# Norms for the bound of the exponents: one full-width matmul per 512 columns, or column strips and a short spreading matmul

## What was changed

The 96 rounds of square, full-width matmul and maximum become 32 groups. A group takes the squares of both query halves of a head (and, for 14 heads and the first two groups, of two key ranges), each into a slot of its own. Two or four matmuls with 32 weight columns of ones write them into the column strips of one bank; one maximum over the bank leaves each strip's value on its 32 partitions; one VectorE operation multiplies that column by a mask of 1/32 per strip (128x4, bf16), and a matmul of ones with these four columns puts each strip's value on all partitions. One or two small maxima combine the two values of a kind. In a head the squares are issued in units 1 and 2 (3 and 4 for the keys), the strips in unit 6, and the short matmul and the bound in unit 8. Before, the squares were in units 1 and 11 (6 and 14 for keys) and the norm matmuls in 6 and 13 (8 and 16).

```diff
--- before.py
+++ after.py
@@ -127,6 +127,7 @@
         self.TMP = at("TMP", 2048, F32, M)
         self.QT = at("QT", 3072, BF16, M)
         self.QSQ = at("QSQ", 1024, BF16, M + 6144)
+        self.QSK = at("QSK", 1024, BF16, M + 14336)
         self.RSTD = at("RSTD", 1024, F32, M + 8192)
         self.MEAN = at("MEAN", 512, F32, M + 12288)
         self.RSO = at("RSO", 512, F32, M + 14336)
@@ -205,6 +206,9 @@
         self.ones_f = DVE.do(lambda e: e.memset(self.ONF[:], 1.0))
         DVE.do(lambda e: e.memset(self.st(0), EPS))
         self.eps = DVE.do(lambda e: e.memset(self.st(1), 1.0))
+        clear = DVE.do(lambda e: e.memset(self.st(8, 4), 0.0))
+        for i in range(4):
+            self.masks = DVE.do(lambda e, i=i: e.memset(self.ST[32 * i:32 * i + 32, 8 + i:9 + i], 1.0 / 32), clear)
 
     def phase_a(self):
         PE, ACT, DVE, POOL = self.PE, self.ACT, self.DVE, self.POOL
@@ -437,33 +441,48 @@
             self.free[banks[half]] = (ev,)
             self.q_ev[h, half] = ev
 
-    def square(self, src, *after):
-
-        sl = self.qsq_n % 2
-        self.qsq_n += 1
-        tok = self.ACT.do(lambda e: e.activation(out=self.QSQ[:, 512 * sl:512 * (sl + 1)], in_=src, func=AF.Square),
-                          self.qsq_used[sl], self.lat, *after)
-        return sl, tok
-
-    def norm(self, sq, b, col):
-
-        sl, sq_tok = sq
-        tok = self.PE.do(lambda e: e.matmul(out=self.bk(b), lhsT=self.ONE[:], rhs=self.QSQ[:, 512 * sl:512 * (sl + 1)],
-                                            start=True, stop=True), sq_tok, *self.free[b])
-        self.qsq_used[sl] = tok
-        got = self.DVE.do(lambda e: e.reduce_max(out=self.st(col), in_=self.bk(b), axis=AX.X), tok, self.bound_done)
+    def sq_place(self, slot):
+        return (self.QSQ if slot < 2 else self.QSK)[:, 512 * (slot % 2):512 * (slot % 2) + 512]
+
+    def square(self, slot, src, *after):
+
+        self.sq_tok[slot] = self.ACT.do(lambda e: e.activation(out=self.sq_place(slot), in_=src, func=AF.Square),
+                                        self.qsq_used[slot], self.lat, *after)
+
+    def norms(self, n, b):
+
+        PE, DVE = self.PE, self.DVE
+        ps, off = self.PP[b // 2], 512 * (b % 2)
+        for i in range(n):
+            tok = PE.do(lambda e, i=i: e.matmul(out=ps[32 * i:32 * i + 32, off:off + 512], lhsT=self.ONE[:, 0:32],
+                                                rhs=self.sq_place(i), start=True, stop=True),
+                        self.sq_tok[i], *self.free[b], tell=(i == n - 1))
+        for i in range(n):
+            self.qsq_used[i] = tok
+        got = DVE.do(lambda e: e.reduce_max(out=self.ST[0:32 * n, 22:23], in_=ps[0:32 * n, off:off + 512], axis=AX.X),
+                     tok, self.diag)
+        self.free[b] = (got,)
+        self.diag = DVE.do(lambda e: e.tensor_tensor(out=self.ST[:, 12:14].bitcast(BF16), in0=AP(self.ST, 22, [[208, 128], [0, 4]]),
+                                                     in1=self.st(8, 4), op=ALU.mult), got, self.masks, self.diag_used)
+
+    def largest(self, b, q_col, k_col=None):
+
+        PE, DVE = self.PE, self.DVE
+        tok = self.diag_used = PE.do(lambda e: e.matmul(out=self.bk(b, 0, 4), lhsT=self.ONE[:], rhs=self.ST[:, 12:14].bitcast(BF16),
+                                                        start=True, stop=True), self.diag, *self.free[b])
+        got = DVE.do(lambda e: e.reduce_max(out=self.st(q_col), in_=self.bk(b, 0, 2), axis=AX.X), tok, self.bound_done)
+        if k_col is not None:
+            got = DVE.do(lambda e: e.reduce_max(out=self.st(k_col), in_=self.bk(b, 2, 2), axis=AX.X), tok, self.kmax)
         self.free[b] = (got,)
         return got
 
     def key_max(self, g, tok):
-        c = 8 + 4 * (g % 2)
-        self.kmax = self.DVE.do(lambda e: e.reduce_max(out=self.st(20 + g % 2), in_=self.st(c, 4), axis=AX.X), tok)
-
-    def bound(self, h, tok):
-
-        q, b = 200 + 2 * (h % 3), 24 + h % 3
-        a = self.DVE.do(lambda e: e.scalar_tensor_tensor(out=self.st(28), in0=self.st(q), scalar=self.st(q + 1),
-                                                         in1=self.st(20 + (h // 4) % 2), op0=ALU.max, op1=ALU.mult),
+        self.kmax = self.DVE.do(lambda e: e.tensor_tensor(out=self.st(20 + g % 2), in0=self.st(14), in1=self.st(15), op=ALU.max), tok)
+
+    def bound(self, h, q_col, tok):
+
+        b = 24 + h % 3
+        a = self.DVE.do(lambda e: e.tensor_tensor(out=self.st(28), in0=self.st(q_col), in1=self.st(20 + (h // 4) % 2), op=ALU.mult),
                         tok, self.kmax, self.bound_done)
         a = self.DVE.do(lambda e: e.tensor_scalar(out=self.ST[:, 29:30].bitcast(I32), in0=self.ST[:, 28:29].bitcast(I32),
                                                   scalar1=0.5, scalar2=float(0x1FBD1DF5), op0=ALU.mult, op1=ALU.add), a)
@@ -525,21 +544,21 @@
         for g in range(8):
             for pr in range(4):
                 key_tile(g, pr)
-        rounds = [("q", 0, 0), ("q", 0, 1), ("q", 1, 0), ("q", 1, 1), ("k", 0, 0), ("k", 0, 1), ("k", 0, 2), ("k", 0, 3)]
-        pend = {}
         for kc in range(16):
-            if kc in pend:
-                kind, n, r, sq = pend[kc]
-                tok = self.norm(sq, 4 + kc % 2, 200 + 2 * n + r if kind == "q" else 8 + r)
-            if 1 <= kc <= 8:
-                kind, n, r = rounds[kc - 1]
-                pend[kc + 2] = (kind, n, r, self.square(self.q_src(n, r), self.q_ev[n, r]) if kind == "q"
-                                else self.square(self.k_src(n, r), self.k_tok[n, r]))
+            n, r = kc // 4, kc % 4
+            if n < 2 and r < 2:
+                self.square(r, self.q_src(n, r), self.q_ev[n, r])
+            elif n < 2:
+                self.square(r, self.k_src(0, 2 * n + r - 2), self.k_tok[0, 2 * n + r - 2])
             for vh in range(2):
                 end = value_tile(kc, vh)
-        self.key_max(0, tok)
-        self.bound(0, self.kmax)
-        self.bound(1, self.kmax)
+            if kc in (4, 8):
+                self.norms(4, 4 + kc // 8)
+            if kc in (6, 10):
+                got = self.largest(4 + kc // 10, 16 + kc // 10, 14 + kc // 10)
+        self.key_max(0, got)
+        self.bound(0, 16, self.kmax)
+        self.bound(1, 17, self.kmax)
         for _ in range(4):
             self.next_unit(end)
         for t in self.owed:
@@ -554,7 +573,8 @@
         PE, ACT, DVE = self.PE, self.ACT, self.DVE
         self.q_ev, self.q_used, self.bound_tok, self.exp_tok = {}, {}, {}, {}
         self.k_tok, self.v_tok, self.owed = {}, {}, []
-        self.qsq_n, self.qsq_used, self.bound_done = 0, [None, None], None
+        self.sq_tok, self.qsq_used, self.bound_done = {}, [None] * 4, None
+        self.diag = self.diag_used = self.kmax = None
         for h, banks in ((0, (4, 5)), (1, (2, 3))):
             for n in range(64):
                 self.q_mm(h, n, banks)
@@ -646,7 +666,6 @@
             self.free[7] = (at_tok[h, n],)
 
         self.turn, self.turned = turn, turned
-        sq = {}
         for J in range(32 * NU + 2):
             h, u = divmod(J, NU)
             if h < 32:
@@ -655,35 +674,29 @@
             if u == 0 and h >= 1:
                 normalise(h - 1, 1, pv_tok[J - 3])
             if h < 32:
-                if u == 1 and 1 <= h <= 30:
-                    sq["q1"] = self.square(self.q_src(h + 1, 1), self.q_ev[h + 1, 1])
                 if u == 2 and h >= 1:
                     normalise(h - 1, 2, pv_tok[J - 3])
                     turn(h - 1, 1)
                 if u == 4 and h >= 1:
                     turn(h - 1, 2)
-                if u == 6 and 1 <= h <= 30:
-                    self.bound(h + 1, self.norm(sq["q1"], 7, 200 + 2 * ((h + 1) % 3) + 1))
                 if u == 8:
                     normalise(h, 0, pv_tok[J - 3])
                 if u == 10:
                     turn(h, 0)
-                if u == 11 and h <= 29:
-                    sq["q0"] = self.square(self.q_src(h + 2, 0), self.q_ev[h + 2, 0])
-                if u == 13 and h <= 29:
-                    self.norm(sq["q0"], 7, 200 + 2 * ((h + 2) % 3))
-                if h < 28 and h % 4 in (1, 2):
+                if 1 <= h <= 30:
+                    keys = h < 28 and h % 4 in (1, 2)
                     g, r = h // 4 + 1, 2 * (h % 4 - 1)
+                    if u in (1, 2):
+                        self.square(u - 1, self.q_src(h + 1, u - 1), self.q_ev[h + 1, u - 1])
+                    if u in (3, 4) and keys:
+                        self.square(u - 1, self.k_src(g, r + u - 3))
                     if u == 6:
-                        sq["k0"] = self.square(self.k_src(g, r))
+                        self.norms(4 if keys else 2, 7)
                     if u == 8:
-                        self.norm(sq["k0"], 7, 8 + 4 * (g % 2) + r)
-                    if u == 14:
-                        sq["k1"] = self.square(self.k_src(g, r + 1))
-                    if u == 16:
```

(7 more changed lines are left out.)

## The program it belongs to

```python
x = x + layernorm(attention(layernorm(x)))      # this part holds the change
x = x + layernorm(lora_moe(layernorm(x)))

# attention: 32 heads of 128, 8 key groups, keys and values through a latent of 32 per group
q = h @ Wq.T ;  k = (h @ Wk_down.T) @ Wk_up.T ;  v = (h @ Wv_down.T) @ Wv_up.T
scores = q @ k.T / sqrt(128), causal
out = softmax(scores) @ v @ Wo.T
```

## The kernel as it stood

| what | value |
|---|---|
| time, median of 3 | 1913.36 us (1912.95 to 1913.69) |
| profiled execution | 1912.73 us, span 1911.2 us |
| TensorE busy | 1865.3 us, 98% of the span |
| ScalarE, VectorE busy | 693.4 us, 693.3 us, 36% each |
| exponentials (L591) | 640, 644 ns each; 272.4 us idle before them, 268.5 us of it for the scores (L578) |
| maxima (L454) | 96, 687 ns each; 99.2 us idle before them, for the norm matmuls (L451) |
| granted clock, cores | 0.995 to 0.997 |

### One profiled run, no edit

The page is one execution under the profiler, slowest core; times in us unless marked ns, Lnnn a source line. Parts: engine busy times, 40 slices in busy tenths (PEclk is TensorE's granted clock), DMA queues, the critical chain, the costliest instruction groups (busy, mean ns, idle before and its releaser), DMA issues.

```text
span 1911.2 us, 30203 instructions; the slowest of 8 cores (1908.8 to 1911.2 us)
## 1 busy us (share of the span) xinstructions
PE 1865.3 (98%) x11432; PEld 946.6 (50%) x11432; DVE 693.3 (36%) x1483; ACT 693.4 (36%) x1026; POOL 135.7 (7%) x266
## 2 busy tenths in 40 slices
PE   6999999999999999999899999999999999999997
PEld 2444455555555555555544444444565444444454
DVE  0497744444444444444401111110773122220167
ACT  2453565666665656665700000000573000000034
POOL 2100100000000000000010000000010100000000
PEclk9999999999999999999999999999999999999998
DMA  9985162222222222222174444444587544444326
GB/s 154 171 136 93 22 112 45 45 45 45 45 45 45 46 51 49 45 46 51 28 139 77 75 75 76 75 77 85 163 193 118 92 83 75 80 79 81 61 111 242
DMA packets 46220, 161.50 MB, mean 85 GB/s; under 512 B 5248, under 2 KB 7424, under 8 KB 46080
## 3 DMA queue, kind: packets, MB, share of 16 engines
q0 software_dynamic: 36576, 125.91, 39.8%
q1 hardware_dynamic: 9504, 33.66, 5.1%
HBM read 268.66 MB, written 16.78 MB: 149 GB/s over the span
## 4 chain that ended last, share of the span: by engine, by line
PE 94%; DMA 3%; issue 1%; ACT 1%; DVE 1%; POOL 0%; DVEq 0%; ACTq 0%; POOLq 0%
PE ps L718 46%; PE ps L422 23%; PE ps L618 7%; PE ps L578 6%; PE ps L250 5%; DMA XO<-xt 3%; PE ps L640 1%; PE ps L451 1%; PE ps L869 1%; PE ps L805 1%; PE ps L913 1%; PE ps L502 1%; ACT PRB L591 1%; PE ps L1022 1%; PE ps L515 1%
## 5 line engine op out<-in xcount | busy, mean ns | idle before, releaser
L422 PE MATMUL ps<-XO,RING 128*128 128x512 bf16 x2048 | 540.2, 379 | 0.0
L591 ACT ACTIVATE PRB<-ps,ST 128x512 bf16<-128x512 f32 (+2 forms) x640 | 410.3, 644 | 272.4 <-PE ps L578 268.5
L718 PE MATMUL ps<-RING,X3T 128*128 128x512 bf16 x2048 | 457.0, 379 | 0.0
L718 PE MATMUL ps<-RING,AT 128*128 128x512 bf16 x2048 | 446.3, 379 | 0.0
L718 PEld LDWEIGHTS ps<-RING,AT 128*128 128x128 bf16 x2048 | 199.3, 98 | 235.5
L718 PEld LDWEIGHTS ps<-RING,X3T 128*128 128x128 bf16 x2048 | 198.9, 98 | 233.4
L422 PEld LDWEIGHTS ps<-XO,RING 128*128 128x128 bf16 x2048 | 193.9, 98 | 156.5 <-issue 1.0
L618 PEld LDWEIGHTS ps<-KV,PRB 128*128 128x128 bf16 x2304 | 182.1, 98 | 146.8 <-issue 3.2
L618 PE MATMUL ps<-KV,PRB 128*128 128x129 bf16 x2304 | 235.9, 221 | 0.6 <-DVE PRB L602 0.5
L578 PE MATMUL ps<-QT,KV 128*128 128x512 bf16 (+3 forms) x768 | 229.2, 326 | 3.7 <-ACT PRB L591 2.1
L738 DVE BATCH_NORM_STATS2 BN<-AU 128x6 f32<-128x512 bf16 x64 | 44.4, 694 | 354.0 <-ACT AU L735 354.0
(11 more groups left out here) (130 smaller groups left out, 1198.0 us busy)
## 6 DMA issues: line engine op xcount, KB each, us to landing
RING<-wq POOLq DMA_DIRECT2D x64, 512.0 KB, 6.3
RING<-wo POOLq DMA_DIRECT2D x64, 512.0 KB, 6.2
RING<-wb POOLq DMA_DIRECT2D x64, 512.0 KB, 6.3
out<-OUT SPq DMA_DIRECT2D x17, 512.0 KB, 2.8
XO<-xt POOLq DMA_DIRECT2D x16, 512.0 KB, 24.4
XT<-xt POOLq DMA_DIRECT2D x16, 512.0 KB, 24.5
STG<-xq SPq DMA_DIRECT2D x16, 512.0 KB, 6.0
XQR<-xq SPq DMA_DIRECT2D x16, 512.0 KB, 5.7
```

The lines of the kernel that those rows point to most:

```text
L422: tok = self.PE.do(lambda e: e.matmul(out=self.bk(banks[half]), lhsT=self.RING[:, col:col + 128], rhs=self.XO[:, 16384 * half + 512 * ic:1 ...
L591: self.exp_tok[J] = ACT.do(lambda e: e.activation(out=self.PRB[:, pb:pb + tot], in_=self.bk(J % 2, 0, tot), func=AF.Exp, bias=self.st(24 + ...
L718: ins = e.matmul(out=self.bk(b), lhsT=A[:, a:a + 128], rhs=self.RING[:, off + 512 * c:off + 512 * (c + 1)], start=(start and c == 0), stop ...
```

## Forecast, written ahead of the run

The prediction took TensorE to bound the heads: 20.7 us of full-width norm matmuls removed against 15.0 us of strip groups and short matmuls added, about 5.5 us gained, giving 1908.0 us, range 1904.5 to 1912.5.

## Timing with the edit

Change in run time: -0.36%.

The changed kernel takes 1906.10 us, the median of five runs, against 1913.18 us for the kernel before, also of five. The ratio is 0.9964, with a 95% interval of 0.9949 to 0.9978. The profiled execution took 1906.51 us, the one before 1912.73 us.

What follows compares the result with a forecast made beforehand.

Steps and rivals of the forecast that it cites:

- Where the kernel is bound: In the heads: TensorE bounds the kernel, busy 667.43 of 670 us, so only its time there counts.
- The rival cause: In the heads: VectorE's removed maxima, 40 us, make the gain; posed with the follow-up experiments, no chance given.
- The price of a lone group of strips: On TensorE: 0.216 us pass, 0.10 us in, 0.11 us back; about 0.41 us, no less for two strips.
- The short matmul: On TensorE, behind each strip group: the matmul of four columns costs an estimated 0.06 us.
- The strongest way to a slower kernel: In the heads: short matmul 0.3 us, exponentials delayed 0.1 us a head; over 25 us added, 1918 us; slower 0.08.
- The sum: TensorE over the kernel: 32 times 0.47, 15.0 us added, against 20.7 us removed; about 5.5 us gained.
- Ahead of the heads: 2 strip groups added before the heads; the 10 full-width norm matmuls outside the 670 us stretch, 2.1 us, removed.
- Bunched squares: On ScalarE: 96 squares as before, up to four in a row; no stall expected, scores run two units ahead.
- VectorE has slack: In the heads: VectorE loses 64 maxima of 0.69 us and gains small operations, off the path.

## Afterwards

### Why the kernel became faster, and why the prediction was right

The main cause is TensorE's time in 14 of the 32 heads. In these, four norm matmuls of full width (0.215 us to the next start, 0.86 us together) became one group of four strips and a matmul of four columns: 0.42 and 0.03 us. Such a head went from 23.38 us (measured between the same matmuls of two heads) to 22.98 us, which is 14 times 0.40 or 5.6 us. In the 16 heads with two norms to do, 0.43 us became 0.45 us and a head went from 22.95 to 22.98 us: nothing gained, 0.5 us lost. Together that is 5.1 us; the stage was measured 5.3 us shorter, 719.68 against 724.97 us. With the keys alone put back to full-width matmuls and a maximum each, it was 725.17 us again, and the kernel took 1912.37 us, as the one before (1912.64 us on that chip).

**Where the kernel is bound.** The prediction said that the heads are bound by TensorE and that only its time counts there. Right. Its busy time in 670 us was 667.43 us before and is 665.06 us after (core 4), and what it waited for in the heads hardly changed: on core 4, 3.4 us for masks and 2.1 us for exponentials before, 3.7 and 1.6 us after. The rival cause was VectorE, which lost 58 maxima of 0.69 us in the heads, 40 us of work. With all 58 put back into units where no operation follows on the same bank, the heads took 719.63 us and the kernel 1906.63 us, as with the change. The squares of ScalarE moved to other units too. That wasn't tried alone; of a gain from it nothing shows but the 0.5 us less of waiting for exponentials on core 4.

**The price of a lone group of strips.** The prediction took it from the first stage of the kernel before, 0.216 us for the pass, 0.10 us on the way in and 0.11 us on the way back, about 0.41 us and not 0.22. Right: 0.42 us in the trace, for two strips as for four. Two runs separate the parts. Strips repeated back to back cost 0.215 us a group (6.46 us in 30 groups); repeated six units later, between matmuls of full width, 0.42 us (12.66 us). The way in and out is thus 0.2 us, as much as a pass. The Trainium skill, TensorEngine Tiling (Array Packing), Key Properties, says that changing the tiling mode drains TensorE, while different tiles can load weights and multiply in parallel. The traces agree with it so far: a group costs 0.42 us between matmuls of full width and 0.215 us next to other strips. Around a group the weights, too, are loaded late: the load for the strips starts with the strips, at 511.77 us, after 0.27 us in which the load side was idle, where the weights of the short matmul were loaded while the matmul ahead of it ran. How the 0.2 us divide between a drain and these loads, no run separates.

**The short matmul.** Estimated at 0.06 us, it costs 0.03 us. It is of full width among others of full width, and no change of mode shows around it. For 32 of them this is 1 us less than was summed up. The strongest way to a slower kernel was that this matmul costs 0.3 us and that the bunched squares delay the exponentials by 0.1 us a head; neither happened.

**The sum.** 15.0 us added against 20.7 us removed made 5.5 us and 1908.0 us. By the measured prices it is 32 x 0.45 = 14.4 us against 96 x 0.215 = 20.6 us, 6.2 us, and the stages of the two traces give 5.3 + 0.85 = 6.15 us. That these agree so closely is in part luck, as the next paragraph shows. The timed medians differ by 7.1 us. The last microsecond isn't attributed to the change: the first stage, where it adds only five small fills on VectorE, ends between 167.00 and 169.16 us over the cores of one execution of the kernel before, and which core is slowest hangs on that.

**Ahead of the heads** the predicted prices, eight passes of 0.216 us against two groups of 0.47 us, give 0.8 us, and 0.85 us came, but not by the sum alone. TensorE now waits 0.50 us for the squares of the first group, which the prediction didn't have (changed kernel, core 3):

```profile
211.44 4.61 PE L534 MATMUL ps<-WKU,LAT 128*128 128x512 bf16 x20
216.55 0.39 PE L457 MATMUL ps<-QSQ,ONE 128*32 128x512 bf16 x2 [0.50 <-ACT QSQ L449]
216.56 0.39 PE L457 MATMUL ps<-QSK,ONE 128*32 128x512 bf16 x2
216.88 1.90 PE L534 MATMUL ps<-WKU,LAT 128*128 128x512 bf16 x8
218.62 0.17 PE L471 MATMUL ps<-ST,ONE 128*128 128x4 bf16 x1
218.65 1.89 PE L534 MATMUL ps<-WKU,LAT 128*128 128x512 bf16 x8
```

With this wait, eight passes (1.7 us) against two groups and two short matmuls (0.9 us) leave 0.3 us. The other half microsecond lies in the value matmuls behind the norms, which before were held up. The timeline of the kernel before, same stretch and core:

```profile
221.62 1.02 PE L515 MATMUL ps<-WKU,LAT 128*128 128x512 bf16 x4
222.60 0.38 PE L451 MATMUL ps<-QSQ,ONE 128*128 128x512 bf16 x1
222.81 2.60 PE L515 MATMUL ps<-WKU,LAT 128*128 128x512 bf16 x10
225.59 3.18 PE L515 MATMUL ps<-WKU,LAT 128*128 128x512 bf16 x14 [0.17 <-DVE KV L496]
```

Ten matmuls from 222.81 to 225.59 us took 2.78 us where ten times 0.216 is 2.16 us, the last part of it idle for VectorE's eviction (L496). That stretch held eight large maxima, and in the changed kernel it holds two. That their removal freed the evictions is read from the two traces; no run tried it alone.

**Bunched squares.** The prediction expected no stall from up to four squares in a row. Right in the heads: in the changed kernel TensorE waited 1.6 us for exponentials on core 4, in 3 places, against 2.1 us in 5 places before. Ahead of the heads it was the 0.50 us above.

**VectorE has slack.** This holds for the sum of its work, not in every unit. The same 58 maxima, with one of them in unit 8 of each head with keys, behind the bound's small operations and ahead of a turn on the same bank, made the heads 3.0 us longer on the four cores whose clock stayed at 1.00 (722.7 us; 723.35 us over all eight), and the kernel took 1909.68 us. So large maxima at that place took back more than half of what the heads had gained.

### What to carry to other kernels

Strips of 32 columns run side by side in one pass, but a lone group between matmuls of full width cost two passes here, 0.42 us, one of them for changing the mode. That made two sums a tie and four a gain of 0.4 us; a repeat laid next to its group added only 0.215 us, so groups side by side should pay for the mode once. Before merging small matmuls, find in the kernel's own trace a place where the mode changes, and take the price from the starts of the matmuls on both sides, not from durations, which overlap.

### What the runs showed of the hardware that was not expected

Groups of two and of four strips cost the same 0.42 us: the strips of a group start 0.01 us apart.

In the last two heads, where no projection fills the gaps, the granted clock of TensorE fell on some cores. Windows of core 0 and of core 3 of the changed kernel (the clock is the third figure from the end):

```profile
932.00:934.00 2.00, 1.47 (x19) 1.01 (x17) 0.96 (x4) 1.66 (x4) 0.00 (x0) 1.00 0.00 0
934.00:939.00 5.00, 4.00 (x32) 3.04 (x29) 2.66 (x11) 3.27 (x6) 0.00 (x0) 0.69 0.00 0
939.00:949.00 10.00, 8.54 (x76) 5.16 (x78) 3.64 (x14) 8.80 (x15) 0.00 (x0) 0.99 0.01 2
```

```profile
934.00:939.00 5.00, 3.67 (x37) 2.26 (x35) 3.33 (x12) 3.96 (x8) 0.00 (x0) 1.00 0.01 3
```

A mean of 0.69 over 5 us holds a stretch at the lower level, 1.2 GHz; four value matmuls last 0.64 us there against 0.39 us on core 3, and the heads of core 0 took 720.91 us against 719.64 us on core 3. Ahead of it TensorE had waited 0.24 us for an exponential and 0.76 us for a mask, as on core 3, where the clock stayed. Core 0 had also waited 0.46 us for another mask, at 933.76 us; but core 6 had all three waits, and its clock stayed at 1.00.

The mean clock from 930 to 955 us was 0.93 on this one core of the changed kernel and 1.00 on all cores of the kernel before and of the kernel with the maxima in other units. It was 0.93 on cores 4 and 5 with the strips issued twice back to back, 0.93 and 0.86 on cores 0 and 7 with the repeat six units later, and 0.90 and 0.91 on cores 5 and 7 with the keys at full width. With the large maxima back it fell on four cores, and mostly before 930 us (0.66, 0.66, 0.66 and 0.79 from 925 to 930 us). What decides which core falls isn't shown. The heads of a core whose clock fell were 1.1 to 2.2 us longer than those of the other cores of the same execution; the longest span moved less, in the changed kernel 1905.0 us on core 0 against 1904.2 us on the next. This is why the stages above are compared by the median of the cores, and that median is itself drawn up where half of them fell.
